# Attention context kept by feature and joined by DMA and GpSimd; the next chunk's add and norm moved ahead of a chunk's choice

### What does this kernel compute?

```python
h = _layernorm(x) * (1 + ca) + sa
# _attn_block(h):
xn = (h - mu) / jnp.sqrt(var + EPS) * ln_gamma + ln_beta
q, k, v = split_heads(einsum('bsh,oh->bso', xn, W_qkv) + b_qkv)   # 16 heads of 16
probs = softmax(einsum('bhqd,bhkd->bhqk', q, k) / sqrt(16))
ctx = einsum('bhqk,bhkd->bhqd', probs, v)                         # back to (b, s, 256)
attn = h + einsum('bsh,oh->bso', ctx, W_out) + b_out
x = x + ga * attn
h = _layernorm(x) * (1 + cb) + sb
# _ffn(h):
probs = softmax(h @ gate_w.T + gate_b)
_, topi = top_k(probs, 2)            # cw: weight of each expert for each row
out = sum_e cw[..., e] * (relu(relu(h @ w1[e] + b1[e]) @ w2[e] + b2[e]) @ w3[e] + b3[e])
x = x + gb * out
```

### Which lines change?

Each step's bank, once copied to SBUF, is moved by eight DMAs: features go to a context kept by feature (`ctx_t`), and each head's row of sums is spread over 16 partitions of `sums`. After two groups of a chunk, DVE takes the reciprocal of 128x32 sums, two DMAs by way of DRAM (`rec_rows`) spread it over partitions (`rec_all`), and POOL multiplies 128x512 of the context in place. That is a join; there are 16, 14 of them in the loop over steps. The context transposes and their ACT copies ahead of the projection go, and so does the turn of the context in the banks of the scores. In the middle stage the projection of the next chunk stands ahead of the gate work on PE, and DVE's add and norm of the next chunk stand between a chunk's modulated rows and its choice. The tiles `rec` and `ctx_tok` go; `small` grows from 384 to 404 columns.

```diff
+            def move_context(n):
+
+                g, c = n // CHUNKS, n % CHUNKS
+                k = g % (HEADS // QUAD) // 2
+                sp.wait_ge(acc_out, n + 1)
+                for j in range(QUAD):
+                    at = (g % 2) * (QUAD * HD) + j * HD
+                    sp.dma_start(ctx_t[at:at + HD, g // (HEADS // QUAD), k, c * CHUNK:(c + 1) * CHUNK],
+                                 acc_sb[32 * j:32 * j + HD, n % 2, :]).then_inc(acc_moved[n % 2], 16)
+                    sp.dma_start(sums[at:at + HD, c, :],
+                                 acc_sb[32 * j + HD:32 * j + HD + 1, n % 2, :]).then_inc(acc_moved[n % 2], 16)
+
+            def spread_reciprocal(q):
+
+                sp.wait_ge(rec_ready, q + 1)
+                if q > 1:
+                    sp.wait_ge(ctx_done, q - 1)
+                rows = rec_rows[q % 2]
+                sp.dma_start(rows.rearrange("h (a n) -> (h a) n", n=32), sums[:, q % CHUNKS, :]).then_inc(rec_out, 16)
+                sp.wait_ge(rec_out, 16 * (q + 1))
+                sp.dma_start(rec_all[:, q % 2, :],
+                             rows.unsqueeze(1).to_broadcast([2 * QUAD, HD, CHUNK])).then_inc(rec_in[q % 2], 16)
...
             for n in range(STEPS):
+                if n - 2 in join_of:
+                    spread_reciprocal(join_of[n - 2])
+                if n > 0:
+                    move_context(n - 1)
...
-            def ctx_out(n):
-
-                pe.wait_ge(acc_out, n + 1)
-                wide_free((CTX, n))
-                for t in range(TILES):
-                    last = nc.tensor.transpose(ctx_bank(n)[:, t * P:(t + 1) * P],
-                                               acc_sb[:, n % 2, t * P:(t + 1) * P], idf[:, :])
-                last.then_inc(ctx_mm, 1)
...
-            def front(c):
+
+
+
+            def project_out(c):
+                pe.wait_ge(ctx_done, JOINS - CHUNKS + c + 1)
                 if c == 0:
-                    pe.wait_ge(ctx_done, STEPS)
                     pe.wait_ge(wog_ready, B)
-                if c:
-                    pe.wait_ge(gl_copied, c)
-                    pe.wait_ge(gl_read, c)
-                for b in range(B):
-                    for k in range(KC):
-                        for t in range(TILES):
-                            last = nc.tensor.transpose(ps[:, 2 * b + k, t * P:(t + 1) * P],
-                                                       ctx_tok[:, b, c * TILES + t, k * P:(k + 1) * P], idf[:, :])
-                    last.then_inc(ct_mm, 1)
-                for b in range(B):
-                    pe.wait_ge(ct_ready, (c * B + b + 1) * KC)
+                    pe.wait_ge(acc_out, STEPS)
+                for b in range(B):
                     if c:
                         pe.wait_ge(proj_read, (c - 1) * B + (b + 1))
                     for t in range(TILES):
                         for k in range(KC):
+                            at = c * CHUNK + t * P
                             last = mm(ps[:, 4 + 2 * b + t // 2, (t % 2) * H:(t % 2 + 1) * H],
-                                      ctx_t[b][:, k, t * P:(t + 1) * P], wog[:, b, k, :],
+                                      ctx_t[:, b, k, at:at + P], wog[:, b, k, :],
                                       start=(k == 0), stop=(k == KC - 1))
                     last.then_inc(proj_mm, 1)
...
-            front(0)
+            project_out(0)
             for c in range(CHUNKS):
+                if c + 1 < CHUNKS:
+                    project_out(c + 1)
                 back(c)
-                if c + 1 < CHUNKS:
-                    front(c + 1)
                 rank(c)
...
-                    act.wait_ge(ctx_mm, n - 1)
+                    act.wait_ge(acc_moved[n % 2], n // 2 * (2 * QUAD * 16))
...
-            front(0)
+            third_root(0)
             for c in range(CHUNKS):
-                third_root(c)
                 second_centred(c)
                 gate_in(c)
+                if c + 1 < CHUNKS:
+                    third_root(c + 1)
                 gate_exponent(c)
-                if c + 1 < CHUNKS:
-                    front(c + 1)
...
-            def context_rec(n):
-
-                if n > 0:
-                    dve.wait_ge(ctx_done, n)
-                dve.wait_ge(ctx_mm, n + 1)
-                v.reciprocal(rec, ctx_of(n)[:, :, :, HD]).then_inc(rec_ready, 1)
-
-            def context(n):
-
-                g, c = n // CHUNKS, n % CHUNKS
-                dve.wait_ge(rec_ready, n + 1)
-                h = QUAD * (g % (HEADS // QUAD))
-                v.tensor_tensor(
-                    ctx_tok[:, g // (HEADS // QUAD), c * TILES:(c + 1) * TILES, h * HD:(h + QUAD) * HD].rearrange(
-                        "p t (j d) -> p t j d", d=HD),
-                    ctx_of(n)[:, :, :, 0:HD], rec.unsqueeze(3).to_broadcast([P, TILES, QUAD, HD]),
-                    ALU.mult).then_inc(ctx_done, 1)
+            def reciprocal_of(q):
+
+                n = join_step(q)
+                dve.wait_ge(acc_moved[n % 2], (n // 2 + 1) * (2 * QUAD * 16))
+                v.reciprocal(sums[:, n % CHUNKS, :], sums[:, n % CHUNKS, :]).then_inc(rec_ready, 1)
...
-                if at > FILLS and at % FILLS == CTX_AT:
-                    context_rec(at // FILLS - 1)
-                    context(at // FILLS - 1)
+                if at >= 0 and at % FILLS == 20 and at // FILLS - 1 in join_of:
+                    reciprocal_of(join_of[at // FILLS - 1])
             top(STEPS - 1)
-            for n in (STEPS - 2, STEPS - 1):
-                context_rec(n)
-                context(n)
+            reciprocal_of(JOINS - 2)
...
+            proj_add(0)
+            reciprocal_of(JOINS - 1)
             for c in range(CHUNKS):
-                proj_add(c)
                 modulate_rows(c)
                 shift_rows(c)
+                if c + 1 < CHUNKS:
+                    proj_add(c + 1)
                 choose(c)
                 place_rows(c)
...
+            def join(q):
+
+                pool.wait_ge(rec_in[q % 2], (q // 2 + 1) * 16)
+                g.tensor_tensor(joined(q), joined(q), rec_all[:, q % 2, :], ALU.mult).then_inc(ctx_done, 1)
...
+                if n - 2 in join_of:
+                    join(join_of[n - 2])
+            join(JOINS - 2)
```

More of the change, by code:

```diff
@@ L101, in build @@
         w_parts = nc.dram_tensor("w_parts", [EXPERTS, P, WROW], f32, kind="Internal").ap()
+        rec_rows = nc.dram_tensor("rec_rows", [2, 2 * QUAD, CHUNK], f32, kind="Internal").ap()
         b3_parts = nc.dram_tensor("b3_parts", [EXPERTS, 2, H], f32, kind="Internal").ap()
@@ L125, in build @@
         turn_at = sb("turn_at", [P, SLOTS], i32)
-        small = sb("small", [P, 384])
+        small = sb("small", [P, 404])
         stage = ExitStack()
@@ L155, in build @@
         free_at_first = piece(3)
-        rec = piece(16).rearrange("p (t j) -> p t j", j=QUAD)
+        sums = piece(CHUNKS * 32).rearrange("p (c n) -> p c n", c=CHUNKS)
         mparts = [sb(f"mparts{n}", [P, 2, PARTS, PAIRS, TILES], f32r) for n in range(2)]
@@ L191, in build @@
         hc_all = sb_late("hc_all", [P, B, KC, CHUNK])
-        ctx_all = sb_late("ctx_all", [P, B, KC, CHUNK])
-        sb_late("below_rows", [P, 4 * WROW - 4 * KC * CHUNK])
+        sb_late("below_rows", [P, 4 * WROW - 2 * KC * CHUNK])
         hrow = sb_late("hrow", [P, 2, CT, ROW])
@@ L206, in build @@
         late.close()
-        ctx_tok = call[:, :].rearrange("p (b t f) -> p b t f", b=B, f=H)
+        ctx_t = call[:, :].rearrange("p (b k s) -> p b k s", b=B, k=KC)
         s1 = call[:, :].rearrange("p (u b n) -> p u b n", u=4, b=B)
@@ L221, in build @@
         hc_t = [hc_all[:, b] for b in range(B)]
-        ctx_t = [ctx_all[:, b] for b in range(B)]
         h_full = t3[:, 0:2 * SLOT].rearrange("p (n s) -> p n s", n=2)
@@ L226, in build @@
         acc_sb = t3[:, QUAD * CHUNK:(QUAD + 2) * CHUNK].rearrange("p (n s) -> p n s", n=2)
+        rec_all = t3[:, (QUAD + 2) * CHUNK:(QUAD + 4) * CHUNK].rearrange("p (n s) -> p n s", n=2)
         cond_b = t3v[:, 0, 0:KC * B * P].rearrange("p (k b n) -> p k b n", k=KC, b=B)
@@ L254, in build, with join_step, joined @@
         ST_AT, ACC = 4, 7
-        SCORE, ST, CTX, TOP = 0, 1, 2, 3
+        ST, TOP = 0, 1
         NF = STEPS * FILLS
[L259 to L264, removed]
+        TOP_AT = 27
+        JOINS = STEPS // 2
+        narrow = [(TOP, 0)]
         for i in range(NF):
             narrow += [(ST, 2 * i), (ST, 2 * i + 1)]
[L267 to L270, removed]
             if i % FILLS == TOP_AT and i // FILLS + 1 < STEPS:
                 narrow.append((TOP, i // FILLS + 1))
-        wide.append((CTX, STEPS - 1))
-        at_wide = {fill: at for at, fill in enumerate(wide)}
         at_narrow = {fill: at for at, fill in enumerate(narrow)}
+        def join_step(q):
+            return (2 * (q // CHUNKS) + 1) * CHUNKS + q % CHUNKS
+        join_of = {join_step(q): q for q in range(JOINS)}
+        def joined(q):
```

(42 more changed lines are left out.)

### Where does the old version spend its time?

How to read it: one execution, slowest core, us unless ns; L and a number is a source line. 1 busy time by engine, 2 the same in 40 slices (tenths; PEclk the granted TensorE clock), 3 DMA queues, 4 the chain that set the end, 5 groups by cost and what they waited for, 6 DMA issues and landing times. The chain is left out here.

```text
span 1978.5 us, 36730 instructions
## 1 busy us (share of the span) xinstructions
PE 1763.1 (89%) x14556; PEld 818.9 (41%) x14556; DVE 1638.3 (83%) x2045; ACT 1397.3 (71%) x2559; POOL 478.4 (24%) x548
## 2 busy tenths in 40 slices
PE   6884999999999999999999999999999561789886
PEld 3451333333333333333333333333334450678775
DVE  7867899999999999999999999999980554556664
ACT  4550588888888888888888888888888431545453
POOL 3441132111321113210000000000000256256555
PEclk8895799999999999999999999999999665999997
DMA  4547013332262242433213103100000224688884
GB/s 149 170 134 124 18 58 118 70 111 69 80 146 79 68 101 81 123 69 102 69 45 62 26 25 57 28 11 10 10 2 2 70 81 169 206 225 218 227 233 59
DMA packets 117684, 183.24 MB, mean 93 GB/s; under 512 B 13126, under 2 KB 89484, under 8 KB 113036
## 3 DMA queue, kind: packets, MB, share of 16 engines
q1 hardware_dynamic: 101036, 159.82, 28.9%
q0 software_dynamic: 16480, 21.11, 5.8%
HBM read 87.34 MB, written 93.03 MB: 91 GB/s over the span
## 5 line engine op out<-in xcount | busy, mean ns | idle before, releaser
L1263 DVE TENSOR_REDUCE small<-ps 128x2 f32<-128x1024 f32 x1024 | 1250.3, 1225 | 57.4 <-PE ps L689 50.5
L1003 ACT ACTIVATE prob<-ps 128x512 f32<-128x512 f32 x1024 | 555.7, 597 | 100.4 <-PE ps L702 83.0
L1003 ACT ACTIVATE t<-ps 128x512 f32<-128x512 f32 x1024 | 555.0, 595 | 87.4 <-PE ps L702 69.3
L702 PE MATMUL ps<-q,k 50*128 50x512 f32 x2048 | 536.4, 501 | 1.4 <-DMA q<-mrows 1.4
L689 PE MATMUL ps<-k,q 48*128 48x512 f32 x2048 | 444.1, 413 | 28.6 <-DMA k<-k_parts 15.5
L702 PEld LDWEIGHTS ps<-q,k 50*128 50x128 f32 x2048 | 208.1, 184 | 431.2 <-ACT t L1003 200.7
L724 PE MATMUL ps<-t,vall 128*17 128x256 f32 x4096 | 322.6, 387 | 8.8 <-ACT t L984 8.8
L724 PE MATMUL ps<-prob,vall 128*17 128x256 f32 x4096 | 321.7, 386 | 0.5 <-ACT prob L1003 0.5
L1558 POOL CAST mparts<-small 128x8 fp32r<-128x8 f32 x64 | 10.4, 191 | 1029.1 <-DVE small L1270 1029.1
L689 PEld LDWEIGHTS ps<-k,q 48*128 48x128 f32 x2048 | 209.6, 192 | 48.2 <-DVE small L1263 31.5
L1647 POOL DMA_INDIRECT out<-ys,hs x92 | 151.4, 1646 | 138.5 <-DVE ys L1477 81.2
(11 more groups left out here) (191 smaller groups left out, 1549.9 us busy)
## 6 DMA issues: line engine op xcount, KB each, us to landing
sorted_rows<-pad_row SPq DMA_DIRECT2D x72, 520.0 KB, 6.2
wx<-w_parts SPq DMA_DIRECT2D x23, 1538.0 KB
q<-q_parts SPq DMA_DIRECT2D x192, 64.0 KB, 2.8
k<-k_parts SPq DMA_DIRECT2D x48, 256.0 KB, 9.7
hs<-sorted_rows SPq DMA_DIRECT2D x23, 520.0 KB, 4.1
q_parts<-parts SPq DMA_DIRECT2D x16, 512.0 KB, 5.7
k_parts<-parts SPq DMA_DIRECT2D x16, 512.0 KB, 7.3
raw<-w SPq DMA_DIRECT2D x24, 256.0 KB
```

Source lines behind the costliest of these rows:

```text
L702: mm(bank_of(i, j), k6[h, n // CHUNKS % 2, r, k * P:(k + 1) * P], q6[h, n % 3, r, :], start=True, stop=True).then_inc(st_mm[j], 1)
L1003: nc.scalar.activation(prob[k % 2][:, 2 * r + j, :], bank_of(i, j), ACT.Exp, scale=HD ** -0.5).then_inc(exp_done, 1)
L1263: v.tensor_reduce(mx[n % 2][:, t, r, :, kb], pair_of(i), AX.X, ALU.max).then_inc(max_done, 1)
```

### How long did it take before?

| what | value |
|---|---|
| median of 3 runs | 1971.63 us (1969.41 to 1978.72) |
| profiled execution, its own time | 1980.35 us |
| its span | 1978.5 us |
| busy: PE, DVE, ACT, POOL | 1763.1, 1638.3, 1397.3, 478.4 us |
| row maxima on DVE, 1024 of them | 1250.3 us busy, 57.4 us idle before them |
| context on DVE, 32 reciprocals and 32 multiplies, mean | 0.25 and 0.42 us |
| a quad of context transposes on PE, 32 of them, mean of one | 0.28 us |
| last row maximum of the attention starts / first context add of the middle stage starts | about 1477.4 / 1533.8 us |
| row places of the four chunks written | 1567.1, 1599.7, 1631.4, 1660.4 us |
| last of the 64 row stores ends | about 1680.3 us |
| POOL's add on a chunk's rows, mean | 2.36 us |

### What did the forecast say?

The prediction took VectorE to bound attention and, after the change, GpSimd's row stores to pace the middle stage. From 1971.6 us it took 21 us for attention and 27 us for the middle stage: 1923 us, range 1900 to 1948.

### What happened to the run time?

New time over old: 0.986, so faster.

The kernel takes 1943.82 us after (median of 4 runs, 1941.77 to 1952.67) against 1971.02 us before (4 runs, 1969.41 to 1978.72): ratio 0.986, 95% interval 0.9838 to 0.9882, which is 27.2 us or 1.4% faster. The two traces differ by more, 1978.5 - 1942.3 = 36.2 us of span, since the traced execution of before took 1980.35 us, the longest seen of that kernel, and that of after 1944.19 us, near its median.

What follows compares the result with a forecast made beforehand.

Steps and rivals of the forecast that it cites:

- VectorE bounds attention: Attention: VectorE takes one maximum after another, 1.235 us each, with no idle time shown, so it sets the pace.
- The break of 0.80 us in the maxima of before: Attention, once per step: maxima resume 0.80 us late because VectorE's reciprocal and multiply stand between and transposes hold score banks.
- 26 us gained at that break: Attention: removing the once-per-step break in the maxima, priced at 0.85 us in each of 30 steps, saves 26 us.
- 5 us lost to new reciprocals: Attention: 16 new reciprocals on VectorE of about 0.3 us each cost 5 us in all, leaving 21 us net.
- The transfers have a step of 40 us to finish in: Attention: the copies by DMA and GpSimd's multiplies are off VectorE and have a 40 us step to finish in.
- Small transfers on SyncE's queue as the way to be slower: Attention: about nine small transfers a step delay the row maxima by 2 us in 31 steps; kernel ends near 1992 us.
- First add of the middle stage 6 us sooner: Middle stage: without context transposes and copies, the first add comes about 6 us sooner after attention.
- four chunks paced by GpSimd's stores at 23 us: Middle stage: 16 row stores and an add make 23 us a chunk; four end near 1653 instead of 1680.3, 27 us sooner.
- Add and norm, put at 8.2 us: Middle stage: 8.2 us of add and norm go into VectorE's 4.85 us idle gap for the gate logits.
- VectorE's 22 us a chunk: Middle stage: with the idle gaps for logits and ranks used, VectorE needs about 22 us a chunk, so GpSimd sets the pace.
- The sum: Whole kernel: 1971.6 less 21 us in attention and 27 us in the middle stage gives 1923 us; experts just move up.
- The chances: Whole kernel: faster 0.90, same 0.05, slower 0.05.

### Why was the prediction right or wrong?

The main cause of the gain is work that TensorE no longer does: the transposes of the context. In attention TensorE set the pace, and without four transposes a step the common step went from 41.04 to 40.12 us; given back alone, four transposes a step made it 40.91 us. In the middle stage, the stretch from the last reduction of attention's maxima to the last row store, 202.0 us became 178.4. With the old order of add, norm and projection put back alone it took 188.8 us, so 13.2 us came with the context that needs no transposes and copies, and 10.4 us with the new order. What kept the kernel at 1943.8 us, 27.2 below the 1971.0 of before, is a stall in two steps of attention: with SyncE's moves issued ahead of the spread of the reciprocals and nothing else changed, the kernel took 1923.4 us.

Step by step, where the forecast was 1923 us, 48 less than before:

- **VectorE bounds attention.** Wrong. Reductions of 0.81 us given back to VectorE in 30 steps changed nothing (40.13 against 40.12 us a step, 1945.2 us in all). Both engines looked full: in one step of before, 700 to 741 us, TensorE was busy for 40.55 us and VectorE for 39.77 of 41. VectorE kept pace with TensorE at 1.23 us a maximum, but behind a delay it took them at 1.15 to 1.19 us. The break of 0.80 us in the maxima of before was read as VectorE's own reciprocal and multiply; TensorE filled the same time, with 0.18 us of waiting for a score bank and 0.63 us of transposes, which the forecast put at nothing. The sign and nearly the size came out right by luck, because both engines lost the same 0.8 us.
- **26 us gained at that break, 5 us lost to new reciprocals.** The gain is 0.92 us in 30 steps, 27.6 us, so that term was right in size. The loss was next to none: a step with a reciprocal takes 40.15 us, those without 40.12 to 40.13.
- **The transfers have a step of 40 us to finish in.** This failed. The sums of a step are needed by the reciprocal 20 fills into the maxima it is placed among, and SyncE issues them behind a wait for another transfer to land. In the two steps in which keys, padding rows and a join fall together, that store landed 12.7 and 12.2 us after its issue, and the reciprocal waited 5.35 and 5.19 us. With the clock that TensorE lost by it, 0.57 of full speed in the 10.8 us behind the first, these places cost 15.7 us. They turned 27.6 us into 11.7. In two more traces of the same attention they cost 22.6 and 22.9 us.
- **Small transfers on SyncE's queue as the way to be slower.** The right place, the wrong victim: the row maxima's loads, for which 2 us in each of 31 steps were named, delayed no common step. The harm came at VectorE's reciprocal, twice.
- **First add of the middle stage 6 us sooner.** It was 4.2, and four chunks paced by GpSimd's stores at 23 us were 26.6, 24.9 and 23.7. That term was mis-sized, 23.5 us in place of 27 (up to 25.9 by the other traces with this middle stage, which takes 176.0 to 178.4 us). Add and norm, put at 8.2 us, take 7.6 us in before (1567.51 to 1575.13), which the sum did not use. VectorE's 22 us a chunk left out 3.7 us of waiting for the projection, which stands ahead of the gate work now, and 2.1 us for the square root. With the old order put back alone, the middle stage took 188.8 us instead of 178.4; before the change it took 202.0. The prediction had put 6 us down to the transposes and nearly all the rest to the order.
- **The sum.** By the traces 11.7 + 23.5 + 1.0 = 36.2 us; by the medians 27.2. The traced execution of before was 9 us above its median, and with one trace of it the place of those 9 us can't be told. That the kernel with the moves first came out at 1923.4 us, the forecast's own number, is luck too: its terms were 21 and 27 us.
- **The chances.** If only a gain of over 2% counts as faster, the 1.4% measured is no change, to which the prediction gave 0.05. The stall made that difference: with the moves first the kernel's ratio to before was 0.9743.

Where the twelve microseconds of the store's landing come from is told by a third step, with keys and a join but without padding rows (SyncE's queue of the kernel after):

```profile
1198.48 2.77 SPq L458 DMA_DIRECT2D k<-k_parts  x6
1201.36 0.37 SPq L528 DMA_DIRECT2D rec_rows<-small  x1
1214.09 0.64 SPq L530 DMA_DIRECT2D t<-rec_rows  x1
```

The store takes 12.7 us there too, behind keys alone, but the moves begin at 1214.77, 16.3 us after the keys' first issue and not 23.7 (563.06 - 539.34), and the step is 40.1 us. So both have a part in the stall: the transfers queued ahead of a store of 16 KB, and the 7.4 us that SyncE takes to issue the padding rows. In the Trainium skill, "DMA: Bandwidth & Descriptors", in "Queues, rings and completion order", each DMA engine takes the descriptors of one issuing engine's queue in their order, though the same section has it that transfers need not complete in the order of issue. By the ring's order a small store comes to its turn behind the large loads issued before it; the trace agrees, 12.7 us behind keys and 2.0 us (1158.38 to 1160.34) in the step before, which loads none. That it is this rule alone was not tested by a run.

### What carries over to other kernels?

An engine without idle time is not shown to be the bound when another is as full. Look how it runs just behind a delay: if it catches up, it has time to spare, and a piece of work given back to each engine in turn settles it. A wait of the issuing engine for a transfer to land holds back everything issued behind it, so issue first what another engine needs soonest, and judge the time left in the step where the most transfers fall together, not in a common one.

### What did the runs show of the hardware?

- A stall of about 5 us in a loop that keeps TensorE full cost 7 to 14 us (7.2 and 8.5 us in one trace, 8.5 and 14.1 in another), the slower step behind it included. TensorE, busy 2.27 of 5.40 us, came back at the lower clock; a fill took 2.13 us instead of 1.23. How long that lasts varies from run to run: it was over by 580 us in one case, about 10 us behind the stall, and only after 923 us, more than 20 us behind it, in another, though TensorE was shown busy all the time from 905 us on. The step behind a stall took 40.5, 41.6 or 47.6 us.
- VectorE's maximum of 128x1024 out of PSUM is shown with 1225 ns at any pace, but starts can stand 1.15 us apart, as behind the added reduction of 0.81 us. The shown duration is more than such an instruction costs in a row of its kind.
- Moving sums of 2 KB by DMA took SyncE 0.59 us of issue, as long as moving features of 32 KB (0.56 to 0.59 us).
- In the middle stage GpSimd's add on a chunk's rows (128x1024, 2.36 us) lengthened some instructions of VectorE. In the kernel after, one of 0.22 us is shown with 3.00 us from 1571.95, beside the add of 1572.50 to 1574.86, and a copy of 0.17 us with 3.02 us from 1597.67, beside the add of 1598.29 to 1600.65. In before an instruction of 0.23 us on 128x64 elements has 2.90, 2.96 and 2.98 us in three chunks, each beside such an add. That holds VectorE up by about 2.7 us each time, in both kernels alike; what the kernel would gain without it was not tested.
